# Mixture-of-experts rows scattered by choice and token, with shared work and one-hot products placed elsewhere

### What does this kernel compute?

```python
logits = xt @ router_w + router_b
scores = softmax(logits) + router_bias
# best 2 of 4 groups (by their maximum), then best 2 experts of 16 inside them
gate = zeros((T, E)).at[arange(T)[:, None], idx].add(vals)
def step(y, p):
    h = silu(xt @ w1 + b1) * (xt @ w2 + b2)
    return y + ge[:, None] * (h @ w3 + b3)
z = silu(xt @ sw1 + sb1) * (xt @ sw2 + sb2) @ sw3 + sb3    # shared expert, 256 wide
x = x + tanh(g_ffn[0]) * (y + z)
```

### What was edited?

Each slot's result rows are scattered by GpSimd with an indirect transfer into a table of two rows for each token (row = choice x 2048 + token); unfilled rows fall out of bounds and are skipped. After the last slot SyncE's queue reads the table in 16 plain transfers, and VectorE adds it to `y`. Logits are made tile by tile with the tokens as the stationary operand. All four ups of the first shared half are put into the routing; ScalarE copies the gate half out of PSUM. The one-hot products are made on VectorE in four chunks. The gate transposes go into slots 0 and 1, and the product with the experts' down biases goes to the second shared half.

```diff
# SyncE
-            def store(s, r):
-                sp.wait_ge(y_out_made, 2 * s + 2)
-                sp.dma_start(slots_y[s], y_out[r][:]).then_inc(y_stored[r], 16)
...
-            sp.wait_ge(slots_found, 2)
-            over_slots(sp, slot)
+            over_slots(sp, load_w)
+            sp.wait_ge(y_scattered[0], 32 * (SLOTS - SLOTS // 2))
+            sp.wait_ge(y_scattered[1], 32 * (SLOTS // 2))
+            for o in range(OCTETS):
+                for i in range(2):
+                    for g in range(2):
+                        sp.dma_start(y2[o][i][g], choices_v[o, i, g]).then_inc(y2_in[o], 16)
# GpSimd
-                pool.tensor_tensor(hot_col[i][:, :, 1], hot_col[i][:, :, 0],
-                                   choice_gates[:, i].unsqueeze(2).to_broadcast(wide), ALU.mult)
...
-                        pool.indirect_dma_start(
-                            out=y[:, n, :], out_offset=None, in_=scratch["slots_y"],
-                            in_offset=bass.IndirectOffsetOnAxis(ap=moe["rows"][:, i, n:n + 1], axis=0),
-                            compute_op=ALU.add).then_inc(combined[o], 16)
+            def scatter(s):
+                pool.wait_ge(y_out_made, 2 * s + 2)
+                for half in range(2):
+                    pool.indirect_dma_start(
+                        out=choices_y, out_offset=bass.IndirectOffsetOnAxis(
+                            ap=moe["slot_row"][:, 2 * s + half:2 * s + half + 1], axis=0),
+                        in_=y_out[s % 2][:, half], in_offset=None,
+                        bounds_check=2 * T - 1, oob_is_err=False).then_inc(y_scattered[s % 2], 16)
...
+            for s in range(2, SLOTS + 4):
+                if s < SLOTS:
+                    gather(s)
+                if s >= 4:
+                    scatter(s - 4)
# ScalarE
+            for o in range(2):
+                shared[0].act_silu(act, o)
+                shared[0].act_gate(act, o)
...
-                        act.wait_ge(y_stored[r], 8 * (s - r))
+                        act.wait_ge(y_scattered[r], 16 * (s - r))
...
+                if isinstance(s, int) and s < 2:
+                    gates_high(2 * s)
+                    gates_high(2 * s + 1)
# VectorE
+            for q in range(4):
+                i, tiles = q // 2, slice(8 * (q % 2), 8 * (q % 2) + 8)
...
+                dve.tensor_tensor(row_of[:], along(lanes[:], 8), spread(lane[:, i, tiles], P), ALU.is_equal)
+                link(dve.tensor_tensor(col_of[:, :, 0], along(columns[:], 8), spread(column[:, i, tiles], COLS), ALU.is_equal))
+                link(dve.tensor_tensor(col_of[:, :, 1], col_of[:, :, 0], spread(choice_gates[:, i, tiles], COLS), ALU.mult))
+                dve.tensor_tensor(col_of[:, :, 0], col_of[:, :, 0], spread(token_numbers[:, i, tiles], COLS), ALU.mult)
...
             for o in range(OCTETS):
-                shared[1].dve_add(dve, o, gain, combined)
+                dve.wait_ge(y2_in[o], 64)
+                for i in range(2):
+                    for g in range(2):
...
+                        dve.tensor_tensor(y[:, n:n + 2], y[:, n:n + 2], y2[o][i][g], ALU.add).then_inc(y2_added, 1)
+                shared[1].dve_add(dve, o, gain)
# TensorE
+                    pe.matmul(ps_l[:, n].rearrange("p s e -> p (s e)"), x_hi[:, c, tokens],
+                              rw[:, c].rearrange("p s e -> p (s e)"), start=c == 0, stop=False)
+                    last = pe.matmul(ps_l[:, n, 0], x_lo[:, c, tokens], rw[:, c, 0], start=False, stop=c == C - 1)
...
+            shared[0].pe_up(pe, 2, True)
+            shared[0].pe_up(pe, 3, True)
+            for q in range(4):
+                pe.wait_ge(hot_made, q + 1)
+                for n in range(8):
+                    last = pe.matmul(ps_slots, hot_row[q % 2][:, n], hot_col[q % 2][:, n].rearrange("p k s -> p (k s)"),
+                                     start=q == 0 and n == 0, stop=q == 3 and n == 7)
...
-            for o in range(OCTETS):
-                shared[0].pe_down(pe, o, (stacked, b3))
-                if o + 2 < OCTETS:
-                    shared[0].pe_up(pe, o + 2)
+            for o in range(3):
+                shared[0].pe_down(pe, o)
...
             turn(0, 0)
+            shared[0].pe_down(pe, 3)
...
-                shared[1].pe_down(pe, o)
+                shared[1].pe_down(pe, o, (stacked, b3))
```

More of the change, by code:

```diff
@@ L934, in act_job, with act_gate, act_h_high @@
                        bias=self.moe["shared_bias"][:, 0, self.half:self.half + 1]).then_inc(self.silu_made, 1)
+    def act_gate(self, act, o):
+        r = o % 2
+        act.activation(self.h_sb[r][:], self.ps_up[2 * r + 1][:], ACT.Identity,
+                       bias=self.moe["shared_bias"][:, 1, self.half:self.half + 1]).then_inc(self.gate_copied, 1)
+    def act_h_high(self, act, o):
+        r = o % 2
         act.wait_ge(self.h_made, o + 1)
@@ L939, in act_job @@
         act.activation(self.h_hi[r][:], self.h_sb[r][:], ACT.Copy).then_inc(self.h_hi_made, 1)
+    def act_job(self, act, o):
+        self.act_silu(act, o)
+        self.act_h_high(act, o)
     def dve_split(self, dve, raw):
@@ L943, in dve_split, with dve_h_copied @@
         dve.tensor_tensor(self.w_lo[:], raw[:], f32(self.w_hi[:]), ALU.subtract).then_inc(self.w_lo_made, 1)
+    def dve_h_copied(self, dve, o):
+        r = o % 2
+        dve.wait_ge(self.silu_made, o + 1)
+        dve.wait_ge(self.gate_copied, o + 1)
+        dve.tensor_tensor(self.h_sb[r][:], self.silu[r][:], self.h_sb[r][:], ALU.mult).then_inc(self.h_made, 1)
+        dve.wait_ge(self.h_hi_made, o + 1)
+        dve.tensor_tensor(self.h_lo[r][:], self.h_sb[r][:], f32(self.h_hi[r][:]),
+                          ALU.subtract).then_inc(self.h_lo_made, 1)
     def dve_h(self, dve, o):
@@ L973, in pe_up @@
             pe.wait_ge(self.w_lo_made, 1)
-        if o >= 2:
+        if copied:
+            if o >= 2:
+                pe.wait_ge(self.gate_copied, o - 1)
+        elif o >= 2:
             pe.wait_ge(self.h_made, o - 1)
@@ L1030, in stage_three @@
             "slot_token": b.sb("slot_token", [P, COLS], mybir.dt.uint32),
+            "slot_row": b.sb("slot_row", [P, COLS], mybir.dt.uint32),
             "slot_gate": b.sb("slot_gate", [P, COLS]),
-            "rows": b.sb("rows", [P, 2, TILES], mybir.dt.uint32),
         }
+        b3 = b.sb("b3", [3 * 32, D], F32R)
         work = [[b.sb(f"s_{name}{i}", [P, 512], dt) for i in range(2)]
@@ L1036, in stage_three @@
         weights = [(b.sb(f"sw_hi{half}", [P, 3, 512], F32R), b.sb(f"sw_lo{half}", [P, 3, 512], F32R))
-                   for half in range(2)]
+                   for half in (1,)]
+        with ExitStack() as first_half:
+            e = Buffers(nc, first_half)
+            weights.insert(0, (e.sb("sw_hi0", [P, 3, 512], F32R), e.sb("sw_lo0", [P, 3, 512], F32R)))
+        stacked = b.sb("stacked", [3 * 32, T], F32R)
+        y_out = [b.sb("y_out1", [P, 2, D])]
+        w_raw = [b.sb(f"w3_raw{i}", [P, 3, 512]) for i in range(2)]
+        rows_in = [b.sb(f"rows_in{i}", [P, 2, D]) for i in range(2)]
         with ExitStack() as early:
@@ L1042, in stage_three @@
             sw_raw = [e.sb(f"sw_raw{half}", [P, 3, 512]) for half in range(2)]
-            logits_t = e.sb("logits_t", [2 * E, 2, 512])
         with ExitStack() as middle:
             e = Buffers(nc, middle)
-            hot_row = [e.sb(f"hot_row{i}", [P, TILES, P]) for i in range(2)]
-            hot_col = [e.sb(f"hot_col{i}", [P, TILES, 2, COLS]) for i in range(2)]
+            hot_row = [e.sb(f"hot_row{i}", [P, TILES // 2, P]) for i in range(2)]
+            hot_col = [e.sb(f"hot_col{i}", [P, TILES // 2, 2, COLS]) for i in range(2)]
+            e.sb("apart0", [P, 64])
+            rows = e.sb("rows", [P, 2, TILES], mybir.dt.uint32)
             nowhere = e.sb("nowhere", [P, COLS])
+            later = e.sb("later", [P, COLS])
+            slot_row_f = e.sb("slot_row_f", [P, COLS])
             slot_hot = e.sb("slot_hot", [E, ROOM], F32R)
@@ L1053, in stage_three @@
             lane_u = e.sb("lane_u", [P, 2, TILES], mybir.dt.uint32)
+            logits = e.sb("logits", [P, TILES, E])
+            masked = e.sb("masked", [P, TILES, E])
+            both = e.sb("both", [P, 2, TILES, E])
+            choice_gates = e.sb("choice_gates", [P, 2, TILES])
+            row = e.sb("row", [P, TILES])
+            group_max = e.sb("group_max", [P, TILES, GROUPS])
+            beats = e.sb("beats", [P, TILES, GROUPS, GROUPS])
+            ties = e.sb("ties", [P, TILES, GROUPS, GROUPS])
+            rank = e.sb("rank", [P, TILES, GROUPS])
+            slots_of = e.sb("slots_of", [P, E])
+            first_slot = e.sb("first_slot", [P, E])
+            last_slot = e.sb("last_slot", [P, E])
+            first_row = e.sb("first_row", [P, E])
+            slot_expert_f = e.sb("slot_expert_f", [P, ROOM])
+            column_u = e.sb("column_u", [P, 2, TILES], mybir.dt.uint32)
+            lane = e.sb("lane", [P, 2, TILES])
```

(210 more changed lines are left out.)

121 lines of the change are left out of this document (44 added, 77 removed).

### What did one profiled run look like?

The page is one execution under the profiler, slowest core; times in us unless marked ns, Lnnn a source line. Parts: engine busy times, 40 slices in busy tenths (PEclk is TensorE's granted clock), DMA queues, the critical chain, the costliest instruction groups (busy, mean ns, idle before and its releaser), DMA issues. The chain is left out here.

```text
span 1645.1 us, 26256 instructions
## 1 busy us (share of the span) xinstructions
PE 1489.9 (91%) x9136; PEld 1322.7 (80%) x9136; DVE 961.0 (58%) x1619; ACT 768.6 (47%) x2008; POOL 154.1 (9%) x138
## 2 busy tenths in 40 slices
PE   7999969999999999999999999999977588889951
PEld 5888868999999999899999899999965468888840
DVE  5322247666767666667666677666655647666421
ACT  3211135555656555556555456555543116777500
POOL 0000000000000000000000000000005313333254
PEclk9999989999999999999999999999997789999975
DMA  7555542111312111322111231121004016876587
GB/s 238 146 167 167 141 179 91 65 39 51 116 66 77 65 39 51 104 78 71 55 55 45 79 109 65 46 71 38 14 1 145 0 64 206 280 258 225 178 141 149
DMA packets 101242, 171.58 MB, mean 104 GB/s; under 512 B 10310, under 2 KB 45162, under 8 KB 97054
## 3 DMA queue, kind: packets, MB, share of 16 engines
q1 hardware_dynamic: 91518, 153.55, 28.3%
q0 software_dynamic: 9632, 16.80, 5.2%
HBM read 128.36 MB, written 49.81 MB: 108 GB/s over the span
## 5 line engine op out<-in xcount | busy, mean ns | idle before, releaser
L84 PE MATMUL ps_q<-xt,wq_hi 128*128 128x256 f32 x1024 | 302.9, 296 | 11.1 <-DMA xt<-x_scratch 11.1
L86 PE MATMUL ps_q<-xt,wq_hi 128*128 128x256 f32 x1024 | 292.2, 285 | 0.0
L85 PE MATMUL ps_q<-xt,wq_lo 128*128 128x256 f32 x1024 | 292.0, 285 | 0.0
L656 ACT ACTIVATE s_sb<-s_sb,nmax 128x128 f32<-128x128 f32 x512 | 199.7, 391 | 130.4 <-DVE nmax L734 130.4
L732 DVE TENSOR_TENSOR s_sb<-ps_s,s_cross 128x512 f32<-128x512 f32 x128 | 88.6, 692 | 241.4 <-ACT s_cross L645 241.4
L84 PEld LDWEIGHTS ps_q<-xt,wq_hi 128*128 128x128 f32 x1024 | 199.2, 195 | 11.7 <-DMA xt<-x_scratch 11.5
L645 ACT ACTIVATE s_cross<-ps_s 128x512 f32<-128x512 f32 x128 | 76.4, 597 | 278.1 <-PE ps_s L809 278.1
L84 PE MATMUL ps_y<-wo_hi,o_hi 128*128 128x512 f32 x512 | 202.9, 396 | 0.9 <-DVE y L712 0.9
L86 PE MATMUL ps_y<-wo_lo,o_hi 128*128 128x512 f32 x512 | 203.3, 397 | 0.0
L85 PE MATMUL ps_y<-wo_hi,o_lo 128*128 128x512 f32 x512 | 203.2, 397 | 0.0
L85 PEld LDWEIGHTS ps_q<-xt,wq_lo 128*128 128x128 f32 x1024 | 199.4, 195 | 0.0
(11 more groups left out here) (239 smaller groups left out, 3206.4 us busy)
## 6 DMA issues: line engine op xcount, KB each, us to landing
xt<-x_scratch SPq DMA_DIRECT2D x32, 1024.0 KB, 4.9
w_raw<-in_L_ffn_ew SPq DMA_DIRECT2D x93, 256.0 KB
slots_y<-y_out SPq DMA_DIRECT2D x31, 512.0 KB
v_full<-v_out SPq DMA_DIRECT2D x64, 128.0 KB, 2.5
k_full<-k_out SPq DMA_DIRECT2D x16, 512.0 KB, 2.8
w_raw<-in_L_xattn_Wq SPq DMA_DIRECT2D x16, 512.0 KB, 4.2
kt_raw<-k_full SPq DMA_DIRECT2D x32, 256.0 KB, 2.7
vt_raw<-v_full SPq DMA_DIRECT2D x32, 256.0 KB, 2.7
```

The lines of the kernel that those rows point to most:

```text
L84: pe.matmul(out, w_hi, x_hi, start=first, stop=False)
L85: pe.matmul(out, w_lo, x_hi, start=False, stop=False)
L86: return pe.matmul(out, w_hi, x_lo, start=False, stop=last)
L656: last = act.activation(s_sb[:, i], s_sb[:, i], ACT.Exp, bias=nmax[:, i:i + 1], accum_out=sums[:, i:i + 1])
```

### How long did it take before?

| what | value |
|---|---|
| median of 3 runs | 1645.01 us (1642.9 to 1645.58) |
| profiled execution: own time, span | 1646.91 us, 1645.1 us |
| PE busy | 1489.9 us (91%) |
| DVE busy | 961.0 us (58%) |
| ACT busy | 768.6 us (47%) |
| POOL busy | 154.1 us (9%) |
| granted TensorE clock, mean | 0.955 |

### Did it help?

Run time went down by 2.8%.

| | before | after |
|---|---|---|
| median | 1643.95 us | 1596.53 us (1594.86 to 1598.46, 4 runs) |
| ratio, 95% interval | | 0.9715 (0.9694 to 0.9735) |
| profiled execution: own time, span | 1646.91, 1645.1 us | 1598.46, 1596.6 us |
| PE busy | 1489.9 us | 1498.1 us |
| DVE busy | 961.0 us | 986.8 us |

The kernel became 47 us faster. No engine's busy time fell: what went is waiting. To see where, stage three is cut at the starts of five instructions that both kernels have: GpSimd's first one, VectorE's first add of the logits, the write of `slot_token`, and the `h` of the first and of the last slot.

The account below looks back on a forecast made before the run. The prediction saw three stretches behind attention with different limits: shared part with routing, slots, tail. Its terms, -26 + 5 + 5 - 42 = -58 us, gave 1587 us, range 1570 to 1610, with chance 0.94 of faster by over 0.2%.

Parts of the forecast that it names:

- the logits: From stage three's start to VectorE's first logits add: logits expected 2 us earlier.
- the slot search: Routing up to the slot list: slots found about 4 us earlier, one-hot products moving to VectorE in four chunks of roughly 3.3 us.
- the shared part: Between slot list and first slot: 20 us shorter, two ups (about 11 us) moving under routing, gate transposes into first two slots.
- the slots: The expert slots: gate transposes in slots 0 and 1 give back 5 us, scattering may cost another 5 us in all.
- the tail: Behind the last store: plain reads of 8.4 MB under adds replace 32 accumulating gathers, 52 us instead of 94, -42 us.
- The rival: Slots: scatters cost 1.84 us, GpSimd paces all 31 at about 8.2 us, over 70 us added, 1655 us; slower given 0.04.

### Why was the prediction right, and which term was mis-sized?

The forecast was 1587 us, 58 us faster, and 1596.5 us were measured, 47 us faster. Direction and mechanisms held; one term had the wrong sign. From the stretches of one execution each, and in the forecast's terms: the logits came out 13.8 us worse than forecast and the slot search 1.5 us worse, the shared part 2.4, the slots 3.0 and the tail 1.8 us better. So the time lies within the range although one term failed: the tail, by far the largest term, was right, and three terms that came out better than forecast by chance offset half of the failed one.

**The tail, the main cause.** Forecast: 42 us less, because scatters during the slots and plain reads behind them replace 32 accumulating gathers. Measured: from the last slot's `h` to the end 53.9 instead of 97.7 us, 43.8 us less. With the old stores and gathers put back alone, the changed kernel took 1640.8 instead of 1596.5 us and this stretch 99.2 us. These 44 us are the main cause of the 47 us. What the rest of the change gained and lost nearly cancels: shared part and slot search 24.9 us less, logits and slots 18.8 us more. Before, GpSimd issued a gather every 1.84 us behind the last store and four times waited for landings of 5.7 to 7.3 us; now 16 plain reads are issued by SyncE's queue, and VectorE takes 9.4 us for 512 tokens, 4.6 us of them for the table's rows. The forecast named the reads, the adds and the stores without saying which sets the pace: it is VectorE. The Trainium skill, "DMA: Bandwidth & Descriptors", section "SWDGE vs HWDGE vs iDMA", says that accumulating and irregular transfers are issued by GpSimd and plain ones by SyncE or ScalarE. The trace agrees: GpSimd issues the 62 scatters and SyncE the 16 plain reads.

**The shared part.** Forecast: 20 us less between the slot list and the first slot, since two ups (11 us) move under VectorE's routing and the gate transposes leave. Measured: 22.4 us less. With the two ups alone put back between the downs the kernel took 1607.0 us, 10.4 us more, and this stretch 38.9 instead of 25.5 us. The forecast took them for hidden during routing, and they are: routing shortens by only 0.8 us without them. The other 9.0 us of the 22.4 were not tried alone; that they come from the gate transposes is the forecast's argument, not shown.

**The slot search.** Forecast 4 us less from one-hot products in chunks on VectorE; routing up to the slot list takes 40.8 instead of 43.3 us, 2.5 us less. A chunk takes 3.14 us on VectorE, as estimated (3.3 us). The fourth shared up holds TensorE until 1317.7 us, when the first chunk has been ready for 2.7 us, so the third chunk waits 1.5 us for it. No run puts the one-hot products back alone.

**The slots.** Forecast 10 us more: 5 for gate transposes in slots 0 and 1, 5 for scatters. Measured 7.0 us more. From slot 0's to slot 2's `h` it takes 19.8 instead of 11.4 us, 8.4 us more, and 19.9 us with the old stores put back, so that it is not the scatters. The trace puts it down to the gate transposes, though no run takes them out alone: ScalarE's four copies for them, 0.6 us each, stand on the chain before the next slot's copies in each of the two slots, TensorE waits 6.3 us for the last of VectorE's low parts of the gates, and behind this wait its granted clock is 0.50 from 1370 to 1376 us, where slot 2's ups run. The forecast put the transposes at 5 us, with no term for this wait or this clock. After slot 2 a slot takes 5.89 us (5.94 before), and with the old stores put back it takes 5.89 us as well: scatters are free here. Only filled rows move, as forecast: the queue of GpSimd moved 16.82 MB in the whole run, and 4,096 rows of 2 KB gathered and as many scattered are 16.8 MB. The rival, in which GpSimd would pace the slots at 8.2 us, failed on its price: a scatter is issued in about 1.0 us, like a gather, not in the 1.54 us of an accumulating gather. Its 8.2 us do not follow from its own prices either: two gathers at 1.35 and two scatters at 1.84 us are 6.4 us. And four issues at 1.35 us are 5.4 us, not the 5.3 us of the forecast.

**The logits, the term that failed.** Forecast: logits 2 us earlier. Measured: the stretch up to VectorE's first logits add grew from 36.8 to 48.6 us, 11.8 us in the wrong direction. This swing of 13.8 us (10.5 us by two other executions with the same logits, in which the stretch is 45.3 us) is by itself as large as the whole shortfall of about 10 us. With the logits alone made as before, the kernel took 1582.0 us, 14.5 us less. In that kernel the stretch is 31.9 us, so that the new form costs 13.4 us or more, and something else in the change gave back about 5 us; what did was not tried. The forecast gave the new form no price of its own: with the tokens stationary there are 128 products with a full load each instead of 32 with 512 moving columns and 32 small folding ones. And it took durations as if the clock stayed: before, 0.76 was granted in the stretch (1242 to 1278 us), after it 0.50 (1250 to 1291 us), at which TensorE starts a logits product every 0.21 us and is busy for 39.98 of 41 us. It thereby became the bound of a stretch in which it had idled before (26.1 of 36 us busy). When the same 128 products were given 128 moving columns instead of 32 or 16, the granted clock was 0.50 until about 1271 us and 1.00 behind that, the stretch fell to 37.9 us and the time to 1591.6 us: more work, and the stretch shorter. A tile of 128 tokens, with four transposes and eight logits products, took 2.48 us at half clock and 1.39 us at full clock. So at least 7.4 of the 13.4 us are the clock. The rest is not settled: loads may have a share, but 16 tiles at 1.39 us are only 22 us, an estimate.

The clock fell while TensorE idled at the start of the stage (0.99 of 7 us busy from 1243 to 1250 us). It fell in the same place before the change, but there it was back at 1.00 from 1268 us on; after the change it stayed at 0.50 to the end of the stretch. The Trainium skill, "TensorE: Matmul & The Clock Gate", section "HAM oscillation — how this bites in real kernels", explains a low clock by waits between bursts of products. The trace agrees for the fall, but not for the 41 us that followed: TensorE waited for about 1 us in them, and the clock was low all the same. What in the products kept it low was not tried further.

### What carries over to other kernels?

Where a result is combined by irregular accumulating transfers at the end, move the irregular half into the loop as a scatter, where the queue has room, and leave plain reads and vector adds for the end; here that was worth 44 us. Work of an engine that idles while another routes is worth moving there, if it lies on the chain where it stands now (10 us for two ups). Before products are turned round so that a copy or a fold goes away, price the new form at both levels of the clock, here 0.21 and 0.11 us for a product with its load, and then look at the granted clock of the stretch: a TensorE that shows 98% busy at 0.50 has become the bound.

### What did the runs show of the hardware?

TensorE stayed at half clock through 41 us in which it showed 39.98 us busy, with products of 16 and 32 moving columns and transposes; with logits products of 128 columns in the same place it left that level at about 1271 us, and a product with its load then started every 0.11 instead of 0.21 us. A scatter of 128 rows of 2 KB is issued by GpSimd in 997 ns, a gather in 1,000 to 1,040 ns, an accumulating gather in 1,541 ns (medians). Four indirect transfers a slot left the slot's 5.89 us unchanged, although GpSimd then shows 118.7 of 165 us busy (50.0 us with gathers alone).
